# Attention kernel on eight cores: V products in groups of three key blocks, a new spread of the maximum units, two more blocks summed by TensorE

## The chip, the cores and the metric

The program runs on the eight cores of one Trainium2 chip. Four cores work on each of the two images, two in each of two roles: cores 0, 2, 4 and 6 have the long role with the global attention and last about 1842 us, cores 1, 3, 5 and 7 have the short window attention and last about 578 us. The metric is the device time of the slowest core in microseconds (us). In the texts PE is TensorE, DVE VectorE, ACT ScalarE, POOL GpSimd and SP SyncE.

## The reference

Only the global ("lofi") attention of the first layer is touched by the change. Cut to that:

```python
N = Hx * Wx                                                  # 9216 queries
q = (x.reshape(Bx, N, C) @ Wl_q).reshape(Bx, N, L_HEADS, HEAD_DIM).transpose(0, 2, 1, 3)
xp = x.reshape(Bx, Hx // WS, WS, Wx // WS, WS, C).mean(axis=(2, 4))
M = Hx // WS * (Wx // WS)                                    # 2304 keys
kv = (xp.reshape(Bx, M, C) @ Wl_kv).reshape(Bx, M, 2, L_HEADS, HEAD_DIM).transpose(2, 0, 3, 1, 4)
attn = jnp.einsum('bhnd,bhmd->bhnm', q, kv[0]) * SCALE
attn = jax.nn.softmax(attn, axis=-1)
out = jnp.einsum('bhnm,bhmd->bhnd', attn, kv[1])
```

There are 6 heads of 32 channels. Around it stand a group norm, a window attention on the other channels, the output projections with a residual, and a second layer with a separable 5x5 convolution of shifted channels; none of these is changed.

## The kernel before

The global attention is `global_attention` (L783). Its work is cut into 36 tiles (`TILES`): 6 heads times 6 chunks of 1536 queries. The 2304 keys of a head are 18 blocks of 128. A block of scores is keys by queries (128 x 1536) and is made in 3 units of 512 queries, so a tile has 54 score units. Two blocks are a pair; a tile has 9 pairs.

For each tile every engine runs its own list of instructions in the order written, and semaphores tie the lists together:

- PE, `max_unit` (L977): scores of 128 queries against 1024 keys into one of two slots of `max_ps` (two matmuls of 512 columns, or four of 256). They serve only to find each query's maximum, about a tile and a half ahead of its use. 27 units make a tile. A unit waits until DVE has read the slot two units back (`max_read`).
- DVE, `read_unit` (L1169) reduces each slot to maxima (L1181); after the 27th unit `split_max` (L1183) forms the f16 halves that SP moves into `q_ring` as two further rows of the queries.
- PE, `scores` (L996): one score unit into one of three banks of `score_ps` (L1005). It waits until ACT has drained the unit three back (`drained`).
- ACT, `exp` (L1056) writes the exponentials into `probs`, a ring of 14 blocks. It waits for the unit to be filled and, once per pair, for the ring place to be free (`adds_done`).
- PE, `weigh` (L1008): V times the exponentials of a pair, 4 quarters of 384 queries per block, into `out_ps` (L1016). It runs two pairs behind the scores (`PV_LAG`).
- POOL, `join` (L1103) issues a DMA that adds the odd block of a pair onto the even one; `add` (L1109) adds the joined pairs up in `prob_sum` (L1122); `divide` (L1124) makes `o_norm` from output and reciprocal (L1130).
- PE, `fold` (L1020): ones times `prob_sum`, the sums over the 128 keys of a block, into a score bank (L1028), in pair 5 of the next tile. ACT copies it out (`move_sum`, L1080), DVE transposes and inverts it (`turn`, `invert`, `turn_back`), ACT spreads it in between (`spread`, L1085). ACT also copies the output out of `out_ps` (`move_out`, L1072).

The order on PE is written out in the loop at L1036: per pair the V product of two pairs ago, in pair 5 the fold, and then six score units with a maximum unit after units 0, 2, 4 (and 5 where four are due; in the first three tiles one pair in three has a fourth). The two V products of the last pairs of a tile fall into the next tile. In the last tile only 6 pairs are added by POOL and DMA, and PE sums the other 6 blocks in the fold at the end.

```python
for i in range(PER_PAIR):
    scores(t, PER_PAIR * pair + i)
    if i in (0, 2, 4, 5) and due:
        max_unit(due.pop(0))
```

## Time and profile before

| | |
|---|---|
| median of 3 runs | 1844.26 us (1842.53 to 1844.73) |
| the profiled execution, its own time | 1845.93 us |
| its span on the slowest core (core 4) | 1844.1 us |
| spans of cores 0, 2, 6 | 1841.6, 1842.2, 1841.8 us |
| mean granted TensorE clock of cores 0, 2, 4, 6 | 0.963 to 0.965 of full speed |
| global attention, first maximum unit to last sum copied out | 231 to 1734 us of the span |

The span is counted from the first to the last instruction of the core; the execution's own time is 1.8 us longer. The global attention fills four fifths of the span. Of the shares of busy time only those of a stretch inside it say something on its tiles. PE's busy time is modelled from the starts of pipelined matmuls, so the starts are the thing to read: from one matmul's start to the next.

### The profile page before, as it was taken

What the parts mean: (1) busy time and instruction counts of PE and PEld (TensorE: products, weight loads), DVE (VectorE), ACT (ScalarE), POOL (GpSimd) and SP (SyncE); (2) the same over time, 40 slices, a digit from 0 to 9 for tenths busy, and PEclk for the clock granted to TensorE, in tenths of its full rate; (3) what the DMA queues carried; (4) which work ended last, traced back from release to release, by engine and by line L of the source; (5) the groups of instructions that cost most, each with busy time, mean ns of one, the idle gap of its engine ahead of it and who ended that gap; (6) DMA issues with size and microseconds to landing.
All of it is one profiled execution on the core that took longest, in us unless ns stands there. A gap on an engine that the chain in (4) does not pass through costs nothing. (4 is left out here: it accounts for less than half of the span.)

```text
span 1844.1 us, 27816 instructions; the slowest of 8 cores (577.9 to 1844.1 us)
## 1 busy us (share of the span) xinstructions
PE 1641.7 (89%) x10762; PEld 623.9 (34%) x10762; DVE 1443.4 (78%) x1546; ACT 1177.7 (64%) x2196; POOL 1396.5 (76%) x678
## 2 busy tenths in 40 slices
PE   0287689999999999999999999999999999998467
PEld 0154413333333333333333333333333333332147
DVE  7777587888888888888888888888888888881184
ACT  1244306677777777777777777777777777767452
POOL 3244205889898999989999989999998999889530
PEclk9999859999999999999999999999999999999878
DMA  9654307899999999999999999999999999999587
GB/s 295 211 156 152 100 20 148 169 182 193 193 191 199 197 191 193 192 195 198 196 187 194 197 201 195 191 185 192 205 197 193 189 191 187 203 195 197 114 236 154
DMA packets 110309, 339.94 MB, mean 184 GB/s; under 512 B 48602, under 2 KB 55546, under 8 KB 108922
## 3 DMA queue, kind: packets, MB, share of 16 engines
q0 software_dynamic: 46224, 252.47, 70.3%
q1 hardware_dynamic: 63722, 84.74, 15.9%
q8 instruction: 87, 1.43, 0.3%
q10 hardware_dynamic: 224, 0.88, 0.1%
q14 instruction: 52, 0.43, 0.1%
HBM read 59.72 MB, written 25.88 MB: 46 GB/s over the span
## 5 line engine op out<-in xcount | busy, mean ns | idle before, releaser
L1181 DVE TENSOR_REDUCE part_max<-max_ps 128x1 f32<-128x1024 f32 (+1 forms) x972 | 1132.8, 1217 | 228.9 <-PE max_ps L992 225.9
L1065 ACT ACTIVATE probs<-score_ps 128x512 f32<-128x512 f32 x1944 | 1027.4, 607 | 383.0 <-PE score_ps L1005 298.4
L1122 POOL TENSOR_TENSOR prob_sum<-prob_sum,probs 128x1536 f32<-128x1536 f32 x249 | 979.7, 3934 | 5.0 <-DMA probs<-probs 4.6
L1005 PE MATMUL score_ps<-q_ring,k_ring 98*128 98x512 f16 x1944 | 639.8, 382 | 14.1 <-DMA q_ring<-maxima 6.2
L992 PE MATMUL max_ps<-k_ring,q_ring 96*128 96x512 f16 (+1 forms) x2160 | 599.6, 368 | 25.6 <-DMA q_ring<-q_parts 10.4
L1107 POOL DMA_DIRECT2D probs<-probs x321 | 376.3, 1177 | 179.1 <-PE out_ps L1016 154.5
L1016 PE MATMUL out_ps<-probs,v_ring 128*32 128x384 f32 x5184 | 486.3, 493 | 8.1 <-ACT out_sb L1072 8.1
L1005 PEld LDWEIGHTS score_ps<-q_ring,k_ring 98*128 98x128 f16 x1944 | 187.0, 97 | 460.2 <-ACT probs L1065 268.7
L992 PEld LDWEIGHTS max_ps<-k_ring,q_ring 96*128 96x128 f16 x2160 | 183.7, 98 | 266.0 <-DVE part_max L1181 137.4
L1016 PEld LDWEIGHTS out_ps<-probs,v_ring 128*32 128x32 f32 x5184 | 138.3, 109 | 267.8 <-issue 140.5
L1122 POOL TENSOR_TENSOR prob_sum<-probs 128x1536 f32<-128x1536 f32 x36 | 132.2, 3672 | 22.0 <-issue 22.0
L715 POOL TENSOR_TENSOR lxl<-lxn,lxh 128x1536 f16<-128x1536 f32 x18 | 58.0, 3236 | 81.6 <-ACT lxh L691 81.6
L648 PE MATMUL lring_ps<-lxh,wh 128*96 128x512 f16 x108 | 45.8, 424 | 42.8 <-issue 23.3
L1080 ACT ACTIVATE sum_sb<-score_ps 128x384 f32<-128x384 f32 x36 | 17.6, 490 | 62.3 <-PE score_ps L1028 62.3
L1156 DVE STREAM_TRANSPOSE sum_t<-sum_sb 128x384 f32<-128x384 f32 x36 | 20.5, 568 | 46.7 <-ACT sum_sb L1080 46.7
L1130 POOL TENSOR_TENSOR o_norm<-out_sb,recip 128x384 f32<-128x384 f32 x36 | 48.5, 1349 | 8.2 <-DVE recip L1167 8.2
L246 PE MATMUL g_ps<-mean_sq,to_g 128*32 128x2 f32 x6 | 0.5, 192 | 58.3 <-DVE mean_sq L201 58.3
L691 ACT CAST lxh<-lxn 128x1536 f16<-128x1536 f32 x18 | 26.3, 1468 | 31.5 <-DVE lxn L264 31.5
L648 PE MATMUL lring_ps<-lxl,wh 128*96 128x512 f16 x108 | 45.2, 418 | 0.0
L648 PE MATMUL lring_ps<-lxh,wl 128*96 128x512 f16 x108 | 45.1, 418 | 0.0
L264 DVE TENSOR_SCALAR lxn<-x_ring,mean_rstd 128x768 f32<-128x768 f32 x36 | 39.2, 1135 | 6.5 <-PEq L291 6.5
L762 DVE SCALAR_TENSOR_TENSOR q_st<-lring_ps,q_st 96x512 f16<-96x512 f32 x36 | 24.5, 683 | 20.9 <-ACT q_st L677 20.9
(138 smaller groups left out, 766.9 us busy)
## 6 DMA issues: line engine op xcount, KB each, us to landing
probs<-probs POOLq DMA_DIRECT2D x321, 768.0 KB, 7.8
pieces<-x SPq DMA_DIRECT2D x9, 1536.0 KB, 20.8
x_ring<-x SPq DMA_DIRECT2D x18, 768.0 KB, 7.3
q_ring<-q_parts SPq DMA_DIRECT2D x108, 96.0 KB, 6.3
q_parts<-q_st SPq DMA_DIRECT2D x24, 288.0 KB, 3.1
attention_out<-o_norm SPq DMA_DIRECT2D x36, 192.0 KB
att_late<-attention_out SPq DMA_DIRECT2D x4, 1152.0 KB, 19.3
xb<-x_mine SPq DMA_DIRECT2D x6, 576.0 KB, 21.5
```

The lines of the kernel that those rows point to most:

```text
L264: last = nc.vector.tensor_scalar(dst[:, dy], src[:, dy], mean_rstd[:, ct, 0:1], mean_rstd[:, ct, 1:2], ALU.subtract, ALU.mult)
L648: last = nc.tensor.matmul(ring_ps[0:M, bank, 0:width], (wh, wl)[a][:, ct, col + mt * M:col + (mt + 1) * M], moving, start=m == 0, stop=m = ...
L691: nc.scalar.copy(xh[:, s % 2, ct, :], xn[:, ct, :]).then_inc(xh_done, 1)
L715: nc.gpsimd.tensor_tensor(xl[:, s % 2, ct, :], xn[:, ct, :], xh[:, s % 2, ct, :], ALU.subtract).then_inc(xl_done, 1)
L992: last = nc.tensor.matmul(max_ps[:, g % MAX_SLOTS, to:to + n], q_ring[0:3 * D, t % SLOTS, qb * LANES:(qb + 1) * LANES], k_ring[0:3 * D, t ...
L1005: nc.tensor.matmul(score_ps[:, n % SCORE_BANKS, :], k_ring[0:3 * D + 2, t // CHUNKS % 2, kb * LANES:(kb + 1) * LANES], q_ring[0:3 * D + 2, ...
L1016: last = nc.tensor.matmul(out_ps[quarter * D:(quarter + 1) * D, 0:QUARTER], v_ring[:, t // CHUNKS % 2, kb * D:(kb + 1) * D], slot(t, kb)[: ...
L1065: nc.scalar.activation(probs[:, kb % RING, at:at + BANK], score_ps[:, n % SCORE_BANKS, :], ACT.Exp, scale=SCALE).then_inc(drained, 1)
L1107: pool.dma_start(slot(t, 2 * pair), slot(t, 2 * pair + 1), accum_op=ALU.add).then_inc(paired[turn % 3], 16)
L1122: nc.gpsimd.tensor_tensor(whole, first, slot(t, 2 * pair), ALU.add).then_inc(adds_done, 1)
L1130: nc.gpsimd.tensor_tensor(o_norm[:, :], out_sb[:, t % 2, :], recip[:, :], ALU.mult).then_inc(o_ready, 1)
L1181: nc.vector.tensor_reduce(out, src, AX.X, ALU.max).then_inc(max_read, 1)
```

## The change

The unit of the order on PE becomes three blocks (a triple, 9 score units; 6 triples per tile) where it was two. The V products of triple k stand after the third score unit of triple k+1 (`WEIGH_AT` = 3), so six groups of three blocks per tile take the place of nine groups of two. The maximum units stand after score units 0, 3, 5, 7 of a triple and, in odd triples (in the first three tiles in all), also after unit 2: four and five in turn, 27 per tile as before.

Blocks 16 and 17 of every tile are no longer joined and added: POOL issues 8 joins and 7 adds per tile where it issued 9 and 8, and PE sums the two blocks with `ones` in the fold ahead of `prob_sum` (three block sums where there was one). The fold stands behind the V products of triple 3. ACT's wait for the ring places of those two blocks becomes a wait for the fold. POOL's list is written out anew; the division of tile t moves from tile t+1 to tile t+2, and SP's saving of it with it. In the last tile POOL adds only 4 pairs; PE sums the other 10 blocks into `max_ps`, which is free by then, each triple's behind its V products, and `prob_sum` at the end.

The core of the diff:

```diff
-    PV_LAG = 2
-    FOLD_PAIR = 5
-    FOLD_UNIT = PER_PAIR * FOLD_PAIR
-    MOVE_OUT_AFTER, SPREAD_AFTER = 9, 44
-    TURN_AT, BACK_AT = 6, 7
-    DIVIDE_PAIR = 6
-    JOIN_LEAD = 2
-    LAST_ADDED = 6
+    WEIGH_AT = 3
+    FOLD_TRIPLE = 3
+    FOLD_UNIT = PER_TRIPLE * FOLD_TRIPLE + WEIGH_AT
+    MOVE_OUT_AFTER, SPREAD_AFTER = 4, 50
+    TURN_AT, BACK_AT = 4, 5
+    ADDED, LAST_ADDED = PAIRS - 1, 4
...
+        def max_after(t, u):
+
+            triple, i = u // PER_TRIPLE, u % PER_TRIPLE
+            return i in (0, 3, 5, 7) or i == 2 and (triple % 2 == 1 or t < CATCH_UP)
...
+            def sum_quarters(to, part, first, stop):
+                for quarter in range(4):
+                    last = nc.tensor.matmul(to[quarter * D:(quarter + 1) * D, :], ones[:, :],
+                                            part[:, quarter * QUARTER:(quarter + 1) * QUARTER], start=first, stop=stop)
+                return last
 
             def fold(t):
                 n = fold_turn(t)
 
-                pe.wait_ge(adds_done, (PAIRS - 1) * t + pairs_added(t) - 1)
                 pe.wait_ge(drained, n - SCORE_BANKS + 1)
...
+                for kb in summed_by_pe(t):
+                    sum_quarters(score_ps[:, n % SCORE_BANKS, 0:QUARTER], slot(t, kb), kb == summed_by_pe(t)[0], False)
+                pe.wait_ge(adds_done, (ADDED - 1) * (t + 1))
+                sum_quarters(score_ps[:, n % SCORE_BANKS, 0:QUARTER], prob_sum[:, t % 2, :], False, True).then_inc(filled, 1)
...
+                    for triple in range(TRIPLES):
+                        due = list(max_units(t, triple))
+                        for i in range(PER_TRIPLE):
+                            if i == WEIGH_AT and triple > 0:
+                                weigh(t, triple - 1)
+                                if t == TILES - 1:
+                                    sum_last(triple - 1)
+                            elif i == WEIGH_AT and t > 0:
+                                weigh(t - 1, TRIPLES - 1)
+                            if i == WEIGH_AT and triple == FOLD_TRIPLE and t > 0:
+                                fold(t - 1)
+                            scores(t, PER_TRIPLE * triple + i)
+                            if max_after(t, PER_TRIPLE * triple + i) and due:
+                                max_unit(due.pop(0))
...
-                    act.wait_ge(adds_done, adds_through(old // KB, old % KB // 2))
+                    if old % KB in summed_by_pe(0):
+                        act.wait_ge(filled, fold_turn(old // KB) + 1)
+                    else:
+                        act.wait_ge(adds_done, adds_through(old // KB, old % KB // 2))
...
+                    join(t, 0)
+                    if t > 0:
+                        add(t - 1, 6)
+                        add(t - 1, 7)
+                    if t > 1:
+                        divide(t - 2)
+                    join(t, 1)
+                    join(t, 2)
+                    join(t, 3)
+                    add(t, 1)
+                    add(t, 2)
+                    if t < TILES - 1:
+                        join(t, 4)
...
```

On PE, inside a tile in the middle of the attention, before: one pair that ends in the fold. `out_ps` rows are V products, `score_ps<-q_ring` rows score units, `max_ps` rows a maximum unit each, `score_ps<-prob_sum` the fold.

```order
L1016 MATMUL out_ps<-probs,v_ring 32x384 x8
L1005 MATMUL score_ps<-q_ring,k_ring 128x512
L992 MATMUL max_ps<-k_ring,q_ring 128x256 x4
L1005 MATMUL score_ps<-q_ring,k_ring 128x512 x2
L992 MATMUL max_ps<-k_ring,q_ring 128x512 x2
L1005 MATMUL score_ps<-q_ring,k_ring 128x512 x2
L992 MATMUL max_ps<-k_ring,q_ring 128x512 x2
L1005 MATMUL score_ps<-q_ring,k_ring 128x512
L1016 MATMUL out_ps<-probs,v_ring 32x384 x8
L1028 MATMUL score_ps<-prob_sum,ones 32x384 x4
```

The same place on PE after the change, from one group of V products to the next, with five maximum units between, and the fold behind the second.

```order
L1021 MATMUL out_ps<-probs,v_ring 32x384 x12
L1010 MATMUL score_ps<-q_ring,k_ring 128x512
L997 MATMUL max_ps<-k_ring,q_ring 128x512 x2
L1010 MATMUL score_ps<-q_ring,k_ring 128x512 x2
L997 MATMUL max_ps<-k_ring,q_ring 128x512 x2
L1010 MATMUL score_ps<-q_ring,k_ring 128x512 x2
L997 MATMUL max_ps<-k_ring,q_ring 128x256 x4
L1010 MATMUL score_ps<-q_ring,k_ring 128x512 x2
L997 MATMUL max_ps<-k_ring,q_ring 128x512 x2
L1010 MATMUL score_ps<-q_ring,k_ring 128x512 x2
L997 MATMUL max_ps<-k_ring,q_ring 128x512 x2
L1021 MATMUL out_ps<-probs,v_ring 32x384 x12
```

Between two V products stood six score units and three maximum units; now stand nine and five there (in every other stretch nine and four, the last row pair before the V products then being two score units), and what is behind them is this:

```order
L1021 MATMUL out_ps<-probs,v_ring 32x384 x12
L1027 MATMUL score_ps<-probs,ones 32x384 x8
L1027 MATMUL score_ps<-prob_sum,ones 32x384 x4
L1010 MATMUL score_ps<-q_ring,k_ring 128x512
L997 MATMUL max_ps<-k_ring,q_ring 128x512 x2
```

The fold has grown from 4 matmuls to 12, in one piece with the V products.

On POOL a tile before, from the joins of pairs 2 and 3 to the division (`DMA` rows are joins, `prob_sum` rows adds, `o_norm` the division):

```order
L1107 DMA probs<-probs 128x1536 x2
L1122 TENSOR_TENSOR prob_sum<-probs 128x1536
L1107 DMA probs<-probs 128x1536
L1122 TENSOR_TENSOR prob_sum<-prob_sum,probs 128x1536
L1107 DMA probs<-probs 128x1536
L1122 TENSOR_TENSOR prob_sum<-prob_sum,probs 128x1536
L1107 DMA probs<-probs 128x1536
L1122 TENSOR_TENSOR prob_sum<-prob_sum,probs 128x1536
L1130 TENSOR_TENSOR o_norm<-out_sb,recip 128x384
```

A whole tile of POOL after the change, from the join of its first pair on:

```order
L1138 DMA probs<-probs 128x1536
L1153 TENSOR_TENSOR prob_sum<-prob_sum,probs 128x1536 x2
L1161 TENSOR_TENSOR o_norm<-out_sb,recip 128x384
L1138 DMA probs<-probs 128x1536 x3
L1153 TENSOR_TENSOR prob_sum<-probs 128x1536
L1153 TENSOR_TENSOR prob_sum<-prob_sum,probs 128x1536
L1138 DMA probs<-probs 128x1536 x2
L1153 TENSOR_TENSOR prob_sum<-prob_sum,probs 128x1536
L1138 DMA probs<-probs 128x1536
L1153 TENSOR_TENSOR prob_sum<-prob_sum,probs 128x1536
L1138 DMA probs<-probs 128x1536
L1153 TENSOR_TENSOR prob_sum<-prob_sum,probs 128x1536
```

Joins and adds no longer alternate: the first join of a tile stands ahead of the last two adds of the tile before, then come the division and three joins in a row.

## Rows read from the trace of the kernel before

**Rows 1.** The page's part 1, share of the whole span.
```profile
PE 1641.7 (89%) x10762; PEld 623.9 (34%) x10762; DVE 1443.4 (78%) x1546; ACT 1177.7 (64%) x2196; POOL 1396.5 (76%) x678
```
**Rows 2.** Busy time by engine, 100 us inside the attention; last granted clock, DMA share.
```profile
core 4: us, PE busy (x) PEld busy (x) DVE busy (x) ACT busy (x) POOL busy (x), PEclk, DMA share, GB/s
...
1000.00:1100.00 100.00, 98.94 (x669) 34.07 (x666) 83.31 (x83) 74.12 (x144) 92.13 (x46) 1.00 0.97 197
```
**Rows 3.** Timeline of PE, one pair: start, us, what, count, idle before.
```profile
1041.30 1.50 PE L1016 MATMUL out_ps<-probs,v_ring 128*32 128x384 f32 x16
1042.73 0.39 PE L1005 MATMUL score_ps<-q_ring,k_ring 98*128 98x512 f16 x1
1042.96 0.60 PE L992 MATMUL max_ps<-k_ring,q_ring 96*128 96x512 f16 x2
1043.40 0.59 PE L1005 MATMUL score_ps<-q_ring,k_ring 98*128 98x512 f16 x2
1043.83 0.59 PE L992 MATMUL max_ps<-k_ring,q_ring 96*128 96x512 f16 x2
1044.26 0.60 PE L1005 MATMUL score_ps<-q_ring,k_ring 98*128 98x512 f16 x2
1044.88 0.61 PE L992 MATMUL max_ps<-k_ring,q_ring 96*128 96x512 f16 x2
1045.32 0.38 PE L1005 MATMUL score_ps<-q_ring,k_ring 98*128 98x512 f16 x1
1045.63 1.50 PE L1016 MATMUL out_ps<-probs,v_ring 128*32 128x384 f32 x16
```
**Rows 4.** Timeline of DVE, the same pair.
```profile
1043.59 3.49 DVE L1181 TENSOR_REDUCE part_max<-max_ps 128x1 f32<-128x1024 f32 x3 [0.84 <-PE max_ps L992]
```
**Rows 5.** Timeline of PE, a pair of tile 2 with four maximum units.
```profile
390.63 0.39 PE L1005 MATMUL score_ps<-q_ring,k_ring 98*128 98x512 f16 x1
...
393.90 0.60 PE L992 MATMUL max_ps<-k_ring,q_ring 96*128 96x512 f16 x2 [0.31 <-DVE part_max L1181]
394.43 1.50 PE L1016 MATMUL out_ps<-probs,v_ring 128*32 128x384 f32 x16
395.86 0.39 PE L1005 MATMUL score_ps<-q_ring,k_ring 98*128 98x512 f16 x1
```
**Rows 6.** Groups by line, 400 to 1600 us: count, busy, mean ns, idle before.
```profile
L1181 DVE TENSOR_REDUCE part_max<-max_ps 128x1 f32<-128x1024 f32 (+1 forms) x813 | 947.3, 1217 | 190.0 <-PE max_ps L992 187.2
L1122 POOL TENSOR_TENSOR prob_sum<-prob_sum,probs 128x1536 f32<-128x1536 f32 x211 | 832.1, 3943 | 4.7 <-DMA probs<-probs 4.6
```
**Rows 7.** Timeline of PE, folds of tiles 2, 18 and 32 and what is around.
```profile
426.33 0.83 PE L1028 MATMUL score_ps<-prob_sum,ones 128*32 128x384 f32 x8
...
1060.33 0.39 PE L1005 MATMUL score_ps<-q_ring,k_ring 98*128 98x512 f16 x1
...
1063.23 1.50 PE L1016 MATMUL out_ps<-probs,v_ring 128*32 128x384 f32 x16
1064.55 0.83 PE L1028 MATMUL score_ps<-prob_sum,ones 128*32 128x384 f32 x8
1065.31 0.39 PE L1005 MATMUL score_ps<-q_ring,k_ring 98*128 98x512 f16 x1
...
1623.27 0.85 PE L1028 MATMUL score_ps<-prob_sum,ones 128*32 128x384 f32 x8
```
**Rows 8.** Timeline of PE, the first V product of a tile.
```profile
1010.37 1.50 PE L1016 MATMUL out_ps<-probs,v_ring 128*32 128x384 f32 x16 [0.21 <-ACT out_sb L1072]
```
**Rows 9.** Timeline of ACT, the pair of rows 3, and a spread in the last tile.
```profile
1043.22 3.15 ACT L1065 ACTIVATE probs<-score_ps 128x512 f32<-128x512 f32 x6 [1.18 <-POOL prob_sum L1122]
...
1716.61 0.53 ACT L1085 ACTIVATE recip_t<-sum_t 128x384 f32<-128x384 f32 x1
```
**Rows 10.** Timeline of POOL, one idle time per tile.
```profile
1025.18 0.85 POOL L1107 DMA_DIRECT2D probs<-probs  x1 [2.85 <-PE out_ps L1016]
```
**Rows 11.** Timeline of PE, the last V products and the last fold.
```profile
1717.11 1.50 PE L1016 MATMUL out_ps<-probs,v_ring 128*32 128x384 f32 x16
...
1720.98 2.79 PE L1016 MATMUL out_ps<-probs,v_ring 128*32 128x384 f32 x32
1727.09 0.85 PE L1028 MATMUL score_ps<-prob_sum,ones 128*32 128x384 f32 x8 [3.33 <-POOL prob_sum L1122]
```
**Rows 12.** Timeline of ACT, the last sum copied out.
```profile
1733.57 0.49 ACT L1080 ACTIVATE sum_sb<-score_ps 128x384 f32<-128x384 f32 x1 [9.25 <-PE score_ps L1028]
```
**Rows 13.** Waits from 1636 to 1745 us: total, times, longest.
```profile
PEld score_ps L1028 <- POOL prob_sum L1122: 6.4, 2, 4.0
```
**Rows 14.** Line L1193, in `split_max`: duration ns min/median/max.
```profile
L1193 DVE TENSOR_SCALAR max_split<-max_rows x36: 180/181/3124, 264.4 to 1663.7; 128x32 f16<-128x32 f32 x36
```

More of the change, by code:

```diff
@@ L1006, in scores, with weigh @@
                                  q_ring[0:3 * D + 2, t % SLOTS, at:at + BANK], start=True, stop=True).then_inc(filled, 1)
-            def weigh(t, pair):
-                pe.wait_ge(drained, exps_for(t, pair))
-                if pair == 0 and t > 0:
+            def weigh(t, triple):
+                pe.wait_ge(drained, exps_for(t, triple))
+                if triple == 0 and t > 0:
                     pe.wait_ge(out_moved, t)
-                for kb in (2 * pair, 2 * pair + 1):
+                for kb in range(3 * triple, 3 * triple + 3):
                     for quarter in range(4):
@@ L1080, in move_sum, with move_last_sum @@
                 nc.scalar.activation(sum_sb[:, :], score_ps[:, n % SCORE_BANKS, 0:QUARTER], ACT.Copy).then_inc(drained, 1)
+            def move_last_sum():
+                act.wait_ge(last_summed, 1)
+                act.wait_ge(inv_step, INV * (TILES - 1))
+                nc.scalar.activation(sum_sb[:, :], max_ps[:, 0, 0:QUARTER], ACT.Copy).then_inc(last_moved, 1)
             def spread(t):
@@ L1097, in _ @@
                 move_out(TILES - 1)
-                move_sum(TILES - 1)
+                move_last_sum()
                 spread(TILES - 1)
@@ L1134, in _ @@
                 for t in range(TILES):
-                    for pair in range(pairs_added(t)):
-                        join(t, pair)
-                        if pair > JOIN_LEAD:
-                            add(t, pair - JOIN_LEAD)
-                        if pair < JOIN_LEAD and t > 0:
-                            add(t - 1, PAIRS - JOIN_LEAD + pair)
-                        if pair == DIVIDE_PAIR and t > 0:
-                            divide(t - 1)
-                for pair in range(LAST_ADDED - JOIN_LEAD, LAST_ADDED):
-                    add(TILES - 1, pair)
+                    join(t, 0)
+                    if t > 0:
+                        add(t - 1, 6)
+                        add(t - 1, 7)
+                    if t > 1:
+                        divide(t - 2)
[6 more added lines that the diff above has]
+                        join(t, 4)
+                        join(t, 5)
+                        add(t, 3)
+                        join(t, 6)
+                        add(t, 4)
+                        join(t, 7)
+                        add(t, 5)
+                add(TILES - 1, 3)
                 divide(TILES - 2)
@@ L1206, in _ @@
                 for t in range(TILES):
-                    for pair in range(PAIRS):
-                        for g in max_units(t, pair):
+                    for triple in range(TRIPLES):
+                        for g in max_units(t, triple):
                             read_unit(g)
```

101 lines of the change are left out of this document (48 added, 53 removed).

## The prediction

> **What bounds the kernel now.** I read the page's part 1 first: POOL, DVE and PE are all busy for over three quarters of the span [rows 1], and that decides nothing. The busy times of a stretch inside the attention come next: PE 98.9 of 100 us at full granted clock (2.4 GHz), POOL 92, DVE 83, and the DMA engines 0.97 [rows 2]. Three of these could be the bound, so I went to the timeline and followed one pair along PE [rows 3] with DVE beside it [rows 4]. Folds 2 and 32 are 1196.94 us apart over 30 tiles [rows 7]: 39.90 us per tile. Seven of the nine pairs of a tile last 4.33 us from V product to V product [rows 3], one 4.98 because the fold is in it (1060.33 to 1065.31, [rows 7]), and what is left of 39.90, 4.61, is the one in which the first V product of a tile waits for the output's copy [rows 8]. So regular a beat is the beat of a loop, and it can be written down link by link. DVE reads the first slot (1.22 us, [rows 6]); the third unit's matmuls wait for that read and start 0.06 behind it, at 1044.88, though PE could have started them at 1044.69; a matmul pair and a score lead to the V products (0.44 + 0.31); these take 1.43 until the next score; the first maximum unit follows 0.23 later; DVE reads it 0.63 after that [rows 3, 4]. 1.22 + 0.06 + 0.44 + 0.31 + 1.43 + 0.23 + 0.63 = 4.32. The bound is this loop of PE and DVE through two slots of `max_ps`. While PE is in the V products DVE runs dry for 0.84 us per pair [rows 4]; while DVE reads, PE is held. The same rule fits a pair of tile 2 with a fourth unit: 5.23 us, the fourth held for another read [rows 5].
>
> **The change part by part, in a tile in the middle.** Where PE has four or five units between two V products, each read takes 1.14 from start to start ((3.49 - 1.22)/2, [rows 4]) and PE brings a unit every 0.87 (1043.83 - 1042.96, [rows 3]). So from the third unit on each waits for the slot two back, and the loop goes through more reads.
>
> - *V products of three blocks* take 2.08 until the next score. The trace has that length: two blocks and the fold's one block sum, 1063.23 to 1065.31 [rows 7].
> - *Triples with five units*: three reads end to end 2 x 1.14 + 1.22 = 3.49, then 0.06, the fifth unit to the V products 0.53 (393.90 to 394.43, [rows 5]), 2.08, 0.23, 0.63: 7.02 us.
> - *Triples with four units*: two reads 1.14 + 1.22 = 2.36, then 0.06, the fourth unit 0.44, two scores 0.22 + 0.31, 2.08, 0.23, 0.63: 6.33 us.
> - Three of each: 40.05 us. Nine old pairs without the fold and the copy are 9 x 4.33 = 38.97. Three changes between V products and scores fewer save 3 x 0.22 ([rows 3]: 1.43 + 0.31 less two blocks of 0.65 and a score of 0.22), but the waits for reads grow by more: 1.08 us per tile on balance.
> - *Fold*: three block sums of 0.65 instead of one (4.98 - 4.33 = 0.65, [rows 7]): 1.95 us. Nothing hides them. They lie on PE in one piece with V products, where DVE already is dry, so they lengthen the loop in full.
> - *Output copy*: the V product that waited for it [rows 8] now comes a triple later; this wait goes, and the copy behind the fifth exponential of a tile ends before the reads let PE go on: 0.
> - *Spread behind unit 50*: 0.53 us on ACT [rows 9] in the middle of nine exponentials. Six exponentials take 3.15 there [rows 9], about 0.5 each; with 0.53 more, the seventh score unit of that triple waits for the exponential three back 0.4 us, of which 0.2 fall where PE would have waited for DVE. 0.2.
> - *`split_max`, `turn`, `turn_back`* now stand between two reads inside a stretch. They delay reads that PE waits for only behind the V products, where DVE has 1.3 to 1.7 us of slack by the same sums (7.02 less five reads, 6.33 less four): 0.
> - *POOL and DMA*: one add (3.94 us, [rows 6]) and one join fewer per tile. POOL is not in the loop: it waits 2.85 us for PE once per tile [rows 10]. 0 gain. The new order puts the first join of a tile, which waits for the V products of triple 0, ahead of the last two adds of the tile before. By the loop these products are done some 10.6 us into the tile; join, two adds of 3.94 end near 19.2; the fold needs them at about 25.6, ACT the ring place of blocks 12 and 13 at 19.3, which the first of them frees at 15.2. 4 us to spare: 0.
>
> The tile: 40.05 + 1.95 + 0.2 = 42.2 us against 39.90, so 2.3 us more.
>
> Here a rule bears on `split_max`. Its TENSOR_SCALAR has a median of 181 ns over the 36 tiles and a longest of 3124 [rows 14]. The Trainium skill, page "SBUF — State Buffer", section "Who interferes with whom", says that a VectorE `tensor_scalar` may take both ports, and then waits until a GpSimd instruction under way has ended; the long row agrees. What it would do here is the second rival.
>
> **The whole sum**, against the profiled execution's 1845.9 us. Tiles 3 to 32: 30 x 2.3 = 69. Tile 33 and what follows the attention: 0. Tiles 0 to 2: all six triples have five units. Three extra units cost 3 x (7.02 - 6.33) = 2.1 where three cost 3 x (5.23 - 4.33) = 2.7 before: 1.7 more per tile, 5 in all. Tiles 34 and 35, mostly without maximum units: an old pair is 3.87 there (1717.11 to 1720.98, [rows 11]); a triple adds three exponentials of 0.5 and a block of 0.65, 6.0, against 1.5 pairs, 5.8: 9 x 0.2 = 1.8. Two folds 2.6. Seven block sums in line in the last tile 4.6. The tail, last V products to the last sum copied, was 12.6 (1720.98 to 1733.57, [rows 11, 12]) with a wait of 3.3 for POOL; now it is the wait for the last exponential 1.1, three blocks, three sums and `prob_sum` 4.5, and 0.35: 6 us, 6.6 less. Other waits for POOL in these tiles, the 2.4 beside the longest [rows 13], and somewhat less before scores, go: -4. Ends: 1.8 + 2.6 + 4.6 - 6.6 - 4 = -1.6. Sum 69 + 5 - 1.6 = +72: 1918 for an execution such as the profiled one, which is 1.7 above the median of the runs; predicted 1916 us.
>
> Bounds of what the rows do not settle: the loops may be off by 0.05 each (0.3 per tile, 10 us); the spread costs 0 to 0.4 (6 us either way); the ends are good to 5 us. That makes 1895 to 1935 for this case.
>
> **Rivals.**
>
> - *POOL and DMA set the beat, and PE's waits only show them.* For it: 92 and 0.97 [rows 2], and ACT's wait that names POOL [rows 9]. Against: the constant beat, and POOL's idle time [rows 10]. Then a tile falls to what PE needs without waits for reads: before, 39.90 less 9 waits of 0.19 and the copy's 0.3 = 37.9; three changes fewer and two sums more, 37.9 - 0.7 + 1.3 = 38.5, 1.4 less: 31 x -1.4 - 2 = -45, 1799 us. Chance 0.07.
> - *The port*: `split_max` moves to another place in POOL's cycle and meets an add in each tile. Then the reads behind it come 2.9 us later [rows 14]; the slack behind a fold triple, 1.3 + 1.95, takes most beside the 0.9 that `split_max` lasts, and about 0.6 us per tile is left: 31 x 0.6 = 19, 1935 us. Chance 0.08.
> - *POOL's new order comes late*: if joins land late enough that add 6 misses ACT's ring wait, each us beyond the 4 to spare is a us per tile; with 2 beyond, +62, 1978 us. Against: joins wait for little now, and one fewer is on the queues. Chance 0.04.
> - *About no change*: half of the reads' waits vanish and the sums overlap with the V products by a third or so. The fold shows no such overlap [rows 7]. Within a few us of 1844; chance 0.03.
>
> **How the numbers follow.** The forecast has 0.78; its own range is 1895 to 1935, and the port's case lies at its upper edge. The lower end goes down to 1888 for a part of the reads' waits that I count double. Faster by over 0.2% (3.7 us, about what a measurement can tell from none): the first rival, 0.07. Within 0.2%: 0.03. Slower: 0.90.
>
> **What would show each step.** From V product to V product 7.02 and 6.33 in turn; 8.97 where the fold is; 12 quarter sums of the fold in 1.95 us; folds 42.2 us apart. DVE dry for 1.3 and 1.7 us per V product, and mean 1217 ns per read unchanged. No wait of a V product for the output's copy. More waiting of POOL for PE, no wait of the fold for `prob_sum`. The last sum copied some 6 us behind the last V products' start. Wrong would be a tile under 40 us, or idle time of PE that names POOL or DMA.

## The result and the profile after

The changed kernel takes 1924.1 us (median of 4 executions, 1921.51 to 1956.97) against 1844.49 (4 executions): 1.0415 times the kernel before, 95% interval [1.037, 1.046]. It is slower by 80 us; 1916 was forecast, in a range of 1888 to 1936. In some executions the cores of one die show a lower clock and last longer, as cores 4 and 6 do in the profiled one (up to 1955 us); the ratios leave such executions out, and so do the times of the first run below (two of its four). The kernel after is read on core 0, which lasted 1919.5 us at a clock of 0.963, and set against core 4 before, 1844.1.

Busy time by engine in the stretch of [rows 2], in the same columns:

```profile
core 0: us, PE busy (x) PEld busy (x) DVE busy (x) ACT busy (x) POOL busy (x), PEclk, DMA share, GB/s
...
1000.00:1100.00 100.00, 97.59 (x661) 33.96 (x659) 79.01 (x80) 70.88 (x140) 74.81 (x37) 1.00 0.83 168
```

PEld stands near the same figure; all others are less busy than in [rows 2]: PE 97.6 in place of 98.9, POOL 75 in place of 92, the DMA engines 0.83 in place of 0.97, DVE 79 in place of 83. A kernel that is slower while every engine has more idle time is held by waits, not by work. The timeline of PE shows where (start, us, what, count); it answers to [rows 3, 7]:

```profile
1045.78 2.14 PE L1021 MATMUL out_ps<-probs,v_ring 128*32 128x384 f32 x24
...
1050.00 0.61 PE L997 MATMUL max_ps<-k_ring,q_ring 96*128 96x256 f16 x4
...
1051.17 0.60 PE L997 MATMUL max_ps<-k_ring,q_ring 96*128 96x512 f16 x2
...
1052.80 2.14 PE L1021 MATMUL out_ps<-probs,v_ring 128*32 128x384 f32 x24
...
1059.11 2.14 PE L1021 MATMUL out_ps<-probs,v_ring 128*32 128x384 f32 x24
...
1066.13 2.14 PE L1021 MATMUL out_ps<-probs,v_ring 128*32 128x384 f32 x24
1068.09 1.47 PE L1027 MATMUL score_ps<-probs,ones 128*32 128x384 f32 x16
1069.38 0.83 PE L1027 MATMUL score_ps<-prob_sum,ones 128*32 128x384 f32 x8
1070.14 0.39 PE L1010 MATMUL score_ps<-q_ring,k_ring 98*128 98x512 f16 x1
...
1074.38 2.14 PE L1021 MATMUL out_ps<-probs,v_ring 128*32 128x384 f32 x24
```

From V product to V product: 7.02 (1045.78 to 1052.80, five maximum units), 6.31 (four), 7.02 (five), and 8.25 with the fold (1066.13 to 1074.38). Within a triple the later maximum units start 1.1 to 1.2 apart (1050.00, 1051.17) though PE could bring one every 0.87. DVE beside it, answering to [rows 4]:

```profile
1048.72 5.75 DVE L1225 TENSOR_REDUCE part_max<-max_ps 128x1 f32<-128x1024 f32 x5 [1.40 <-PE max_ps L997]
1055.73 4.62 DVE L1225 TENSOR_REDUCE part_max<-max_ps 128x1 f32<-128x1024 f32 x4 [1.26 <-PE max_ps L997]
1062.05 3.49 DVE L1225 TENSOR_REDUCE part_max<-max_ps 128x1 f32<-128x1024 f32 x3 [1.70 <-PE max_ps L997]
...
1066.04 0.18 DVE L1237 TENSOR_SCALAR max_split<-max_rows 128x32 f16<-128x32 f32 x1
```

Five reads end to end, dry for 1.26 us while PE is in the V products; four reads, dry for 1.70. PE waits for DVE, then DVE for PE, in turn, once per triple. Groups by line from 400 to 1600 us, answering to [rows 6]:

```profile
L1225 DVE TENSOR_REDUCE part_max<-max_ps 128x1 f32<-128x1024 f32 (+1 forms) x772 | 894.2, 1214 | 253.0 <-PE max_ps L997 253.0
...
L1138 POOL DMA_DIRECT2D probs<-probs x228 | 201.1, 950 | 207.8 <-PE out_ps L1021 207.7
```

A read is as long as before (1214 ns); DVE's idle time ahead of reads rose from 190.0 to 253.0 us although there are fewer tiles in the stretch. POOL's joins now wait 207.7 us for PE.

The folds of tiles 2 and 32 in the timeline of PE give the tile, as [rows 7] did before:

```profile
437.87 0.83 PE L1027 MATMUL score_ps<-prob_sum,ones 128*32 128x384 f32 x8
...
1700.88 0.83 PE L1027 MATMUL score_ps<-prob_sum,ones 128*32 128x384 f32 x8
```

1263.01 / 30 = 42.10 us per tile, against 39.90. The 75.4 us between the two spans fall so, by the first score unit of each tile: tiles 0 to 2 +8.8 (46.8, 51.0, 44.1 in place of 46.6, 43.8, 42.7); tiles 3 to 32 +66; tile 33 -0.2; tile 34 -1.6; tile 35 to the last sum copied out +3.1; all the rest -0.9. The middle is as forecast. Two places are not, tile 1 and the ends. For the ends core 4 is not the best measure of before: from tile 33 to the last sum its four long cores took 130.2, 131.3, 132.4 (core 4) and 131.3 us, and tile 34 took 39.6 on the other three, as after. Against their mean of 131.3 the kernel after, 133.7 on cores 0 and 2, has lost 2.4 us there.

Tile 1, on DVE, POOL and PE:

```profile
349.95 2.04 DVE L1237 TENSOR_SCALAR max_split<-max_rows 128x32 f16<-128x32 f32 x1
...
352.13 3.57 DVE L1225 TENSOR_REDUCE part_max<-max_ps 128x1 f32<-128x1024 f32 x3
```
```profile
348.53 3.42 POOL L1153 TENSOR_TENSOR prob_sum<-prob_sum,probs 128x1536 f32<-128x1536 f32 x1
```
```profile
317.94 0.41 PE L1010 MATMUL score_ps<-q_ring,k_ring 98*128 98x512 f16 x1 [4.56 <-DMA q_ring<-maxima]
...
353.41 1.04 PE L997 MATMUL max_ps<-k_ring,q_ring 96*128 96x512 f16 x2 [2.86 <-DVE part_max L1225]
354.38 4.07 PE L1021 MATMUL out_ps<-probs,v_ring 128*32 128x384 f32 x24
```

`split_max`'s first instruction lasts 2.04 us instead of 0.18 and ends at 351.99, 0.04 behind the end of POOL's add (348.53 + 3.42 = 351.95). The next read starts behind it, PE's maximum unit waits 2.86 us for that read, and the V product behind this idle time takes 4.07 instead of 2.14: from 354 to 359 us the granted clock is 0.50. From V product to V product this triple lasts 12.15 and the next 9.30; in tile 2 they last 8.95 and 7.01. Ahead of its first score tile 1 waits 4.56 us for its maxima, where 2.58 was waited before; that lies in the 46.8 of tile 0.

The last tile: PE, the granted clock of the stretch, and the last sum on ACT.

```profile
1759.27 3.48 PE L1021 MATMUL out_ps<-probs,v_ring 128*32 128x384 f32 x24
...
1778.81 3.84 PE L1021 MATMUL out_ps<-probs,v_ring 128*32 128x384 f32 x24
...
1802.10 1.37 PE L1010 MATMUL score_ps<-q_ring,k_ring 98*128 98x512 f16 x3 [0.32 <-ACT probs L1090]
1804.94 2.14 PE L1021 MATMUL out_ps<-probs,v_ring 128*32 128x384 f32 x24 [1.48 <-ACT probs L1090]
```
```profile
1778.00:1783.00 5.00, 4.90 (x34) 1.74 (x38) 0.00 (x0) 1.90 (x4) 2.18 (x3) 0.66 0.87 171
```
```profile
1809.73 0.49 ACT L1111 ACTIVATE sum_sb<-max_ps 128x384 f32<-128x384 f32 x1 [2.09 <-PE max_ps L1027]
```

From the end of the last scores (1802.10 + 1.37 = 1803.47) to the last sum 6.26 us pass, about the 6 that were forecast (4.79 of them from the start of the last V products). But two V products take 3.48 and 3.84 us instead of 2.14. The stretch of the second has a granted clock of 0.66, so that part of it ran at 1.2 GHz. 1.34 + 1.70 = 3.0 us that nothing in the sum stood for. Before, core 4 had one such product in this tile (2.79 for 1.50 at 1687.22) and core 0 none.

### The profile page after: what moved, and what is told of

Read it like the earlier page. It is cut to its first block and busy times, and to the rows that moved or that the text cites. A ratio compares the mean times of both kernels' runs of the same rounds, so it can differ in the third digit from the quotient of the medians.

```text
span 1955.2 us, 28853 instructions; the slowest of 8 cores (581.1 to 1955.2 us)
## 1 busy us (share of the span) xinstructions
PE 1742.9 (89%) x11354; PEld 658.8 (34%) x11354; DVE 1426.7 (73%) x1546; ACT 1172.9 (60%) x2196; POOL 1235.8 (63%) x604
## 5 line engine op out<-in xcount | busy, mean ns | idle before, releaser
L1153 POOL TENSOR_TENSOR prob_sum<-prob_sum,probs 128x1536 f32<-128x1536 f32 x212 | 773.7, 3649 | 60.4 <-DMA probs<-probs 54.1
L997 PE MATMUL max_ps<-k_ring,q_ring 96*128 96x512 f16 (+1 forms) x2160 | 617.3, 377 | 37.5 <-DVE part_max L1225 11.5
L1138 POOL DMA_DIRECT2D probs<-probs x284 | 249.0, 938 | 385.0 <-PE out_ps L1021 363.6
L997 PEld LDWEIGHTS max_ps<-k_ring,q_ring 96*128 96x128 f16 x2160 | 177.6, 99 | 308.5 <-DVE part_max L1225 191.1
L1021 PEld LDWEIGHTS out_ps<-probs,v_ring 128*32 128x32 f32 x5184 | 150.5, 113 | 270.1 <-issue 189.6
L1153 POOL TENSOR_TENSOR prob_sum<-probs 128x1536 f32<-128x1536 f32 x36 | 125.9, 3498 | 22.4 <-issue 22.4
L1027 PE MATMUL score_ps<-probs,ones 128*32 128x384 f32 x560 | 53.6, 502 | 0.0
L1161 POOL TENSOR_TENSOR o_norm<-out_sb,recip 128x384 f32<-128x384 f32 x36 | 35.9, 997 | 17.4 <-DVE recip L1211 17.4
L1211 DVE STREAM_TRANSPOSE recip<-recip_t 128x384 f32<-128x384 f32 x36 | 20.5, 568 | 34.2 <-ACT recip_t L1116 34.2
```

The lines of the kernel that those rows point to most:

```text
L997: last = nc.tensor.matmul(max_ps[:, g % MAX_SLOTS, to:to + n], q_ring[0:3 * D, t % SLOTS, qb * LANES:(qb + 1) * LANES], k_ring[0:3 * D, t ...
L1021: last = nc.tensor.matmul(out_ps[quarter * D:(quarter + 1) * D, 0:QUARTER], v_ring[:, t // CHUNKS % 2, kb * D:(kb + 1) * D], slot(t, kb)[: ...
L1027: last = nc.tensor.matmul(to[quarter * D:(quarter + 1) * D, :], ones[:, :], part[:, quarter * QUARTER:(quarter + 1) * QUARTER], start=firs ...
L1138: pool.dma_start(slot(t, 2 * pair), slot(t, 2 * pair + 1), accum_op=ALU.add).then_inc(paired[turn % 4], 16)
L1153: nc.gpsimd.tensor_tensor(whole, first, slot(t, 2 * pair), ALU.add).then_inc(adds_done, 1)
L1161: nc.gpsimd.tensor_tensor(o_norm[:, :], out_sb[:, t % 2, :], recip[:, :], ALU.mult).then_inc(o_ready, 1)
```

## The experiments

The theory from here on is the prediction's: the tile is set by rounds of PE and DVE through the two max slots, with the fold in a row behind them; POOL, DMA and ACT lie beneath. The rivals: POOL and DMA set the beat; ACT's three score banks set it; the port does, by which an instruction of POOL holds up `split_max`. Expectations are quoted as they were written before each run. Times are medians, ratios those to the kernel before run beside.

**Undoing or doing one part.** *The two sums alone, in the kernel before* (blocks 16 and 17 summed in the fold, pairs kept):

```diff
-    LAST_ADDED = 6
+    LAST_ADDED, ADDED = 6, PAIRS - 1
...
-            return LAST_ADDED if t == TILES - 1 else PAIRS
+            return LAST_ADDED if t == TILES - 1 else ADDED
...
-                turn = PAIRS * t + pair
-                pool.wait_ge(pv_done, turn + 1)
+                turn = ADDED * t + pair
+                pool.wait_ge(pv_done, PAIRS * t + pair + 1)
```

> The kernel before with one part of the change: pairs and their order stay, but PE sums blocks 16 and 17 in the fold and POOL does 8 joins and 7 adds per tile. Loop theory (PE and DVE through the two slots set the beat, the fold lies on PE in full): the pair with the fold grows from 4.98 to 6.27 us, the tile from 39.88 to 41.2; 34 folds x 1.29 = +44, less 2 to 5 us of waits for POOL in the last tiles: 1883 to 1888 us. Rival 1 (POOL and DMA set the beat before): below 1844, since POOL loses 4.6 us per tile. Rival 2 (the added sums are partly hidden): 1850 to 1870.

Measured: 1881.8 and 1884.9 us. Its fold on PE:

```profile
1006.03 1.50 PE L1016 MATMUL out_ps<-probs,v_ring 128*32 128x384 f32 x16
1007.35 0.83 PE L1028 MATMUL score_ps<-prob_sum,ones 128*32 128x384 f32 x8
1007.99 1.47 PE L1028 MATMUL score_ps<-probs,ones 128*32 128x384 f32 x16
...
1012.29 1.50 PE L1016 MATMUL out_ps<-probs,v_ring 128*32 128x384 f32 x16
```

6.26 us from V product to V product where 4.97 stood before: the 1.3 us of two block sums appear in full, with POOL relieved of a ninth of its work and nothing gained from that. POOL and DMA did not set the beat.

*The other part: triples, with all nine pairs summed by POOL.* First in the changed kernel's POOL order, with one join and one add more:

```diff
-    ADDED, LAST_ADDED = PAIRS - 1, 4
+    ADDED, LAST_ADDED = PAIRS, 4
...
                         add(t - 1, 7)
+                        add(t - 1, 8)
...
+                        join(t, 8)
```

> The changed kernel with that part undone: triples stay, POOL joins and adds all nine pairs, the fold is one block sum. Loop theory: the triple with the fold falls from 8.95 to 7.66 us, the tile from 42.10 to 40.8; 34 x -1.29 = -44: 1880 us, and with the run above the two parts add up (before, pairs with sums, triples without, both). Rival (POOL cannot keep up with nine pairs in this order, since the first join of a tile stands ahead of the last adds): waits of the fold or of exponentials for POOL, above 1890 us.

Measured: 1961.69 us, ratio 1.0628 [1.0607, 1.0649]. The theory's 1880 missed by 80. Tiles were irregular, from 40.8 to 46.8 us. I first read this as POOL being out of time; the rows of one tile say more (POOL, then DVE, then PE):

```profile
1028.82 11.24 POOL L1153 TENSOR_TENSOR prob_sum<-prob_sum,probs 128x1536 f32<-128x1536 f32 x3
1040.02 1.00 POOL L1161 TENSOR_TENSOR o_norm<-out_sb,recip 128x384 f32<-128x384 f32 x1
```
```profile
1037.58 2.52 DVE L1239 TENSOR_SCALAR max_split<-max_rows 128x32 f16<-128x32 f32 x1
1040.13 0.93 DVE L1241 SCALAR_TENSOR_TENSOR max_split<-max_rows,max_split 128x32 f16<-128x32 f32 x1
```
```profile
1040.20 0.85 PE L1027 MATMUL score_ps<-prob_sum,ones 128*32 128x384 f32 x8 [0.39 <-POOL prob_sum L1153]
...
1042.25 0.61 PE L997 MATMUL max_ps<-k_ring,q_ring 96*128 96x512 f16 x2 [0.88 <-DVE part_max L1227]
```

Three adds in a row end at 1040.06. The fold waits for the third. And `split_max`, which falls beside them, waits too: its first instruction ends at 1040.10, its second at 1041.06, behind the division that ends at 1041.02. The read behind them is late, and PE waits 0.88 more. Over the 36 tiles (duration min/median/max):

```profile
L1239 DVE TENSOR_SCALAR max_split<-max_rows x36: 181/2200/3187, 264.6 to 1773.8; 128x32 f16<-128x32 f32 x36
L1241 DVE SCALAR_TENSOR_TENSOR max_split<-max_rows,max_split x36: 191/932/942, 264.8 to 1775.1; 128x32 f16<-128x32 f32 x36
```

This is the port's rival, in this kernel in most tiles. How much of the 80 us is the late fold and how much `split_max` isn't separated. Whether it was POOL's order or its amount of work had to be told apart: *the same nine sums, with joins and adds alternating as in the kernel before.*

```diff
-                    join(t, 0)
-                    if t > 0:
-                        add(t - 1, 6)
-                        add(t - 1, 7)
-                        add(t - 1, 8)
...
+                    for pair in range(LAST_ADDED if t == TILES - 1 else ADDED):
+                        join(t, pair)
+                        if pair > 2:
+                            add(t, pair - 2)
+                        if pair < 2 and t > 0:
+                            add(t - 1, ADDED - 2 + pair)
+                        if pair == 1 and t > 1:
+                            divide(t - 2)
```

> The changed kernel with all nine pairs of a tile summed by GpSimd, as in the run at 1961 us, but with GpSimd's joins and adds alternating as in the kernel before (an add stands two joins behind the join of its pair) instead of three adds in a row at the start of a tile. Theory (in that run GpSimd's order was late and not its work): the fold no longer waits for the third add of the row, tiles are regular at 40.05 + 0.65 + 0.2 = 40.9 us, the time is about 1880, and the triples alone cost 1.0 us a tile and the two sums 1.3. Rival (nine joins and adds don't fit into the triples' rhythm in any order, since three blocks are released at a time and the engine idles in between): tiles irregular, above 42, the time at 1920 or more, with the fold or ScalarE waiting for prob_sum.

Measured: 1876.89 us, ratio 1.0156 [1.0134, 1.0178]; nearly all tiles in the middle 40.8 us (core 4). Its fold:

```profile
1039.42 2.14 PE L1021 MATMUL out_ps<-probs,v_ring 128*32 128x384 f32 x24
1041.38 0.83 PE L1027 MATMUL score_ps<-prob_sum,ones 128*32 128x384 f32 x8
```

The fold follows its V products at once; it did not in the run at 1961. The amount of work was no obstacle, the order was. So the change has two prices: triples alone +0.9 us a tile (40.8 against 39.9), the two sums +1.3 (42.1 against 40.8, and 41.2 against 39.9 in pairs). They add up.

*The changed kernel with that POOL order and its two sums on PE* (the loop of the diff above, `ADDED` = `PAIRS - 1`):

> The changed kernel, its two sums on TensorE kept, with GpSimd's joins and adds alternating. Theory (what the first tiles cost beyond the forecast comes from GpSimd's new order, which puts an add beside split_max in tile 1; in the run with nine sums in alternation tile 1 took 44.1 us): tile 1 falls from 51.0 to 45-46 us, the tiles in the middle stay at 42.1, the time is 5 to 7 us lower, 1917-1919. Rival 1 (tile 1 is long because of the triples' first maxima, whatever GpSimd's order is): tile 1 at 50 or more, 1922-1926. Rival 2 (the port in the middle of the attention: in the new order split_max meets an add or the division in each tile): its first instruction has a median of over 1 us, the tile is at 43 or more, the time at 1945 or more.

Measured: 1921.19 us, ratio 1.0412 [1.0396, 1.0427]. Tile 1 fell from 51.0 to 45.3, the middle stayed at 42.1: the place was right. The median is 3 lower than that of the changed kernel and not 5 to 7, and the intervals of the two ratios overlap: a gain in the whole time isn't shown. On core 0 some of it was lost at the end: five V products of the last two tiles are at 3.4 us or more, two of them:

```profile
1775.08 3.83 PE L1021 MATMUL out_ps<-probs,v_ring 128*32 128x384 f32 x24
1785.37 3.84 PE L1021 MATMUL out_ps<-probs,v_ring 128*32 128x384 f32 x24
```

From tile 33 to the last sum it took 138.5 us. Core 2 of the same execution has two such products, took 133.7 there, and ends at 1913.7, 4.8 below core 2 of the changed kernel. And the wait was not abolished but moved: in tile 0 the first instruction of `split_max` lasts 3.40 us, at a smaller price (tile 0 takes 47.1 for 46.8).

*The last tile alone, in the kernel before* (four pairs added by POOL, ten blocks summed behind their V products in a max bank):

```diff
-    LAST_ADDED = 6
+    LAST_ADDED = 4
...
                     weigh(TILES - 1, pair)
-                fold(TILES - 1)
+                    sum_last(pair)
+                fold_last()
```

> The kernel before with one part of the change alone: in the last tile GpSimd sums four pairs instead of six, and TensorE sums the other ten blocks in line behind their V products in a max bank. Theory (as the prediction reckoned it): the three inline pairs inside the tile cost 1.3 us each of which 0.8 lies in TensorE's waits for exponentials, 1.5 us; the last sum is copied 6 to 7 us behind the last V products' start instead of 12.6; 4 to 5 us faster, 1839-1841. Rival (the inline sums push scores, and with them the last exponentials, back by as much as the tail gives, as the two last tiles of the changed kernel together suggest, which came out 1.5 longer and not 1.6 shorter): 1843-1847.

Measured: 1841.92 us of 12 executions against 1846.0 of 18, ratio 0.999 [0.9969, 1.0012]: the medians differ by 4.1 as expected, but the interval of the ratio still holds no change. The traces are clearer (last V products on PE and last sum on ACT, core 4; before, [rows 11, 12]):

```profile
1724.62 1.50 PE L1017 MATMUL out_ps<-probs,v_ring 128*32 128x384 f32 x16
...
1730.70 0.49 ACT L1107 ACTIVATE sum_sb<-max_ps 128x384 f32<-128x384 f32 x1 [1.45 <-PE max_ps L1035]
```

6.1 us from the last V products to the last sum instead of 12.6. From tile 33 to the last sum the four long cores took 126.8 to 128.1 us, 127.4 in the mean, 3.9 less than before. So in the traces, one execution of each kernel, the theory holds and the rival falls: the inline sums gain, though the whole time is too noisy to show it. What the changed kernel lost in its last tile came with the triples, where two V products ran long; on the long cores of this kernel none did.

**The loop and its slots.** *Reads half as long, in both kernels.* DVE reads only half of each slot, so that the maxima leave out half of the keys; all else is done in full:

```diff
-                    out, src = part_max[:, qb, r % FULL:r % FULL + 1], max_ps[:, g % MAX_SLOTS, :]
+                    out, src = part_max[:, qb, r % FULL:r % FULL + 1], max_ps[:, g % MAX_SLOTS, 0:WIDE // 2]
...
```

> The changed kernel with DVE reading only half of the columns of each slot, so that the maxima are over half of the keys; PE, ACT and POOL do all of their work. Loop theory: reads of about 0.6 us from start to start no longer hold PE; what is left per triple is PE's own 6.30 (five units) and 5.96 (four units, where ACT's loop is the longer one), the tile 3 x 12.26 + 1.95 + 0.2 = 38.9 instead of 42.1; 33 x -3.2: 1818 us, faster than before. Rival (POOL or DMA are next at 40 to 41 us per tile): 1860 to 1890 us. Rival (reads are not what holds PE): no change.

> The kernel before, in which each read takes only the first half of its max slot: it leaves out half of the keys of every maximum, while TensorE still computes them all. Theory (the loop of TensorE and VectorE through two slots sets the pair at 4.32 us, and nothing lies close beneath): with reads of about 0.65 instead of 1.22 us the pair falls to TensorE's own work of some 4.1, the tile from 39.9 to about 38, the time to 1765-1785. Rival 1 (GpSimd's adds and the DMA of the probabilities lie just beneath, as the triples with all nine sums on GpSimd suggested): the tile stays at 39 or more, 1810-1840, with TensorE waiting on ScalarE for scores and ScalarE on GpSimd or the probabilities for its buffers. Rival 2 (ScalarE's exponentials hold the pair at 4.3 just as well): no change, 1835-1845, with the idle time of the weight loads moved from max <- DVE to score <- ACT.

Measured: the changed kernel 1863.41 (ratio 1.0087 [1.0063, 1.0112]), the kernel before 1790.75 (0.9711 [0.9694, 0.9729]). Shorter reads on DVE give 61 and 54 us, so the reads are in the loop of both; the tiles are 40.5 and 38.3. Pairs then reach PE's own work, 4.13 us each, with everything else near its limit too:

```profile
1000.00:1100.00 100.00, 98.66 (x695) 35.68 (x697) 56.37 (x88) 76.56 (x148) 94.39 (x47) 1.00 1.00 204
```

That answers the first rival: POOL and DMA did not set 39.9, yet at 38.3 they are full, and some tiles of this run last 39.2 to 39.7. The triples missed the expected 1818. What holds them there is, by the trace, ACT (waits of the weight loads from 900 to 1300 us: total, times, longest; the changed kernel, then half reads, and in it one wait of PE and one triple on ACT):

```profile
PEld score_ps L1010 <- ACT probs L1090: 35.2, 115, 0.4
```
```profile
PEld score_ps L1010 <- ACT probs L1090: 74.9, 256, 0.4
```
```profile
1006.96 0.38 PE L1010 MATMUL score_ps<-q_ring,k_ring 98*128 98x512 f16 x1 [0.43 <-ACT probs L1090]
```
```profile
1017.62 4.62 ACT L1090 ACTIVATE probs<-score_ps 128x512 f32<-128x512 f32 x9 [1.90 <-PE score_ps L1010]
```

The wait for score banks doubles as the wait for reads goes. Nine scores follow each other between two V products here where six did, through the same three banks; ACT works off its nine exponentials without a pause, and idles 1.90 us beside the V products. The total alone proves little: the pairs with half reads show 89.1 us of this wait in the same stretch and yet run at PE's own pace. No run shortens the exponentials, so this cause is read from the rows and not tested.

*Another spread in the changed kernel*, to see whether the waits for reads can be avoided by order:

```diff
-            return i in (0, 3, 5, 7) or i == 2 and (triple % 2 == 1 or t < CATCH_UP)
+            if t >= CATCH_UP and triple % 2 == 0:
+                return i in (1, 3, 5, 7)
+            return i in (0, 2, 3, 5, 7)
```

> The changed kernel with the unit that follows score unit 0 of an even triple moved behind score unit 1, from tile 3 on. Loop theory: the four-unit triple loses one score of the way from its last read to the V products, 6.32 to 6.11 us; 3 per tile, 31 tiles: -20 us, 1904 us. Rival (ACT's three score banks hold PE there, a loop of nine exponentials and the V products of 5.96 us plus what stands outside it): no change, 1924 us.

Measured: 1926.35, ratio 1.0446 [1.0425, 1.0466]; no gain. From 900 to 1300 us the weight loads of maximum units wait less for DVE (43.8 to 35.0 us), those of scores more for ACT:

```profile
PEld score_ps L1012 <- ACT probs L1092: 46.7, 162, 0.4
```

A shift of units within a triple changes which of the two waits PE meets.

*Four slots of 512 in place of two of 1024*, each with its own wait and read, the same work:

```diff
-                if g >= MAX_SLOTS:
-                    pe.wait_ge(max_read, g - MAX_SLOTS + 1)
+                    if k % (len(parts) // 2) == 0 and g >= MAX_SLOTS:
+                        pe.wait_ge(max_read, 2 * (g - MAX_SLOTS) + to // BANK + 1)
...
+                for i in range(2):
+                    dve.wait_ge(maxqk_done, 2 * g + i + 1)
+                    half = max_ps[:, g % MAX_SLOTS, i * BANK:(i + 1) * BANK]
```

> The kernel before with its two max slots cut into four halves of 512, each with its own wait and its own read (972 reads of 1024 become 1944 of 512; the work is the same). Theory (the round trip of a slot sets the pair, and it is shorter when TensorE may refill the first half while the second is read): the loop of the pair falls from 4.32 to about 3.95 and TensorE's own work of some 4.1 takes its place; the tile goes from 39.9 to 38-39, the time to 1775-1815. Rival 1 (GpSimd and the DMA lie just beneath): 1815-1840, with no difference from the kernel with half reads. Rival 2 (twice as many reads with their own start and hand-over make VectorE's chain longer): slower than before, 1860-1950, with VectorE without idle time between reads.

> The changed kernel with its max slots cut into four halves of 512 in the same way. Theory (the serial rounds of TensorE and VectorE set the triples at 7.02 and 6.32, less by the half of a read that now lies beside TensorE's next product): five-unit triples fall to about 6.6-6.8, four-unit ones to 6.0-6.2, the tile from 42.1 to about 40.8, the time to 1870-1890. Rival 1 (ScalarE's three score banks hold the triples, as with half reads): not below 1863, and the weight loads for scores wait on ScalarE for 200 us. Rival 2 (the doubled start of reads costs what the overlap gives): 1915-1940.

> The kernel with pairs and four half slots (1807 us) with the last tile's inline sums added. Theory: the two add up, 1800-1804. Rival (the inline sums give nothing): 1805-1810. Both stay about 2% below the kernel before, if the fine slots hold up in more rounds.

Measured: pairs 1807.31 (ratio 0.9768 [0.9743, 0.9793]); triples 1903.34 (1.032 [1.0252, 1.0389]); pairs with the last tile's inline sums 1801.38 (0.9744 [0.9723, 0.9766]). The pair of the first, PE and then DVE:

```profile
1003.18 1.50 PE L1016 MATMUL out_ps<-probs,v_ring 128*32 128x384 f32 x16
...
1007.32 1.50 PE L1016 MATMUL out_ps<-probs,v_ring 128*32 128x384 f32 x16
```
```profile
1005.26 3.68 DVE L1184 TENSOR_REDUCE part_max<-max_ps 128x1 f32<-128x512 f32 x6 [0.46 <-PE max_ps L991]
```

4.14 us, PE's own work again, with all keys read: PE refills a half while DVE reads the other. DVE does 6 reads in the time of 3 and is busier; it is dry for 0.46 us instead of 0.84 [rows 4]. The triples fell from 42.1 to 41.0 us a tile; 40.8 and 1870 to 1890 were expected, so the theory's size was a little large (the profiled execution took 1892.7), and the first rival's floor of 1863 was not reached. For pairs with inline sums, the two intervals overlap; that the 6 us between the medians come from the inline sums isn't settled.

**The port.** *`split_max`'s TENSOR_SCALAR as a two-input instruction:*

```diff
-                nc.vector.tensor_scalar(max_split[:, 0, :], max_rows[:, :], -1.0 / STEP, None, ALU.mult).then_inc(dve_step, 1)
...
+                nc.vector.scalar_tensor_tensor(max_split[:, 0, :], max_rows[:, :], -1.0 / STEP, zeros[:, :], ALU.mult, ALU.add).then_inc(dve_step, 1)
```

> The changed kernel with split_max's TENSOR_SCALAR written as a SCALAR_TENSOR_TENSOR with a tile of zeros, so that the same product is formed by an instruction with two inputs in SBUF. Theory (the TENSOR_SCALAR alone is held by GpSimd's add, and in tile 1 that holds the max slot for 2.86 us and TensorE's next V product starts at a lower clock): all 72 of the two-input kind take about 191 ns, the triple of tile 1 that took 12.14 us takes 7 to 8, and the time is about 5 us lower, 1917-1921. Rival (any small SBUF instruction of VectorE in that place waits for the add): one of them shows about 2 us in tile 1 and the time stays at 1922-1926.

Measured: 1925.61, tile 1 at 51.5 us: the rival. The first instruction of the two (duration min/median/max):

```profile
L1241 DVE SCALAR_TENSOR_TENSOR max_split<-max_rows,zeros x36: 191/193/2053, 263.1 to 1738.7; 128x32 f16<-128x32 f32 x36
```

Its 2053 ns take the place of the 2035 of the TENSOR_SCALAR, and end at 351.02, 0.05 behind an add of POOL (350.97). My theory that only the TENSOR_SCALAR is held fell. The Trainium skill, page "SBUF — State Buffer", section "Who interferes with whom", says that a VectorE instruction with two inputs in SBUF contends with a GpSimd instruction that reads SBUF; these 2053 ns, and the 932 beside the division above, agree. What decides is whether POOL is in an instruction at that moment: in the middle of the changed kernel `split_max` starts its first instruction at 1066.04, 2.5 us after the division ended (1063.51), in a gap of POOL.

## Why the prediction was right, and where it was not

- *The bound.* Right. Shorter reads (61 and 54 us) and finer slots (38 us in pairs) move the time, relieving POOL does not. In the triples another limit lies close beneath, 40.5 us with half reads, which the prediction did not weigh.
- *Triples.* 7.02 and 6.33 forecast, 7.02 and 6.31 measured; DVE dry for 1.26 and 1.70 (1.3 and 1.7). What the triples save in changes between V products and scores is less than what the longer rounds of reads cost: +0.9 us a tile with the fold unchanged.
- *Fold.* 1.95 forecast, 8.25 - 6.31 = 1.94 measured; in pairs 1.3 more than before. But I gave the fold's interval as 8.97: I put it to five units, while four follow it. The triples' sum of a tile isn't touched by that.
- *Output copy, spread, turn, turn_back.* No row of the trace after has a V product waiting for `out_sb`. The triple with the spread takes 6.48 against 6.32, +0.16 (0.2). The transposes lie between reads without a longer interval.
- *POOL and DMA.* No gain, as forecast, and the new order isn't late: from 400 to 1600 us ACT's waits that name POOL are 2.3 us, and the fold has none. The margin is small. In the run at 1961 us, with one join and one add more in the list, the row of adds shown begins 8.85 us ahead of the V products with the fold (10.9 in the changed kernel) and lasts 3.9 us longer, and that triple takes 8.95 against 6.96.
- *The tile.* 42.2 forecast, 42.10 measured; 30 tiles +66 for 69.
- *Tiles 0 to 2: wrong in size*, +8.8 for +5. Where `split_max` meets no add, tiles 1 and 2 cost 1.5 and 1.4 more than before (45.3 and 44.1, alternating order), near my 1.7. The step that failed is "`split_max` ...: 0": tile 1 lost 5.7 us to the new order of POOL (51.0 against 45.3). I had weighed this mechanism as a rival in every tile at 0.6 us; at this length it happened once, for ten times that, since PE's next V product then also starts at the lower clock. For tile 0 I counted 1.7 with a fold that it does not have; it came out 0.2 longer.
- *The ends: wrong in sign*, +2.4 against the mean of the long cores (+1.3 against core 4) for -1.6. The tail of 6 us (6.26) came, and the part alone gave 3.9 in pairs. The -4 for waits for POOL that go was taken too high, since tile 34 takes 39.66 as it did on three of the four cores before. And the last tile's triples were under-sized: I had counted all V products at 2.4 GHz, and two took 3.0 us more. Of these errors the runs size the second; the rest of the difference isn't traced to a row.
- *The rivals.* "POOL and DMA set the beat" fell. The port and the late POOL order are real mechanisms: both are in the run at 1961 us, and the changed kernel avoids them in the middle (the port by 2.5 us).

The errors partly cancel, which is luck: +3.8 in the first tiles and +2.9 at the ends (against core 4) stand beside -2.7 in the middle and -0.9 in the rest, and the spans of core 0 and core 4 differ by 75.4 where the sum was 72. The median came out 8 us above the forecast. 3.4 of that is the sum. The rest lies in which executions are set side by side: I took off 1.7 because the profiled one before was above its median, while core 0 after, 1919.5 and the 1.8 between span and time, is 2.8 below the median of 1924.1 (in the execution at 1924.46 the long cores took 1919.1 to 1922.7 us, and the slowest one counts).

## What to carry to other kernels

When two engines hand work through two slots, write down the round trip; larger groups on the first engine lengthen the time in which the second is dry; here smaller slots or shorter reads brought time back (2.3% in the pairs by halving the slots, with the same work). Take an edit that relieves an idle engine and loads the busy one at its full price. And check small SBUF instructions on DVE against POOL's list: which order POOL works in decided 85 us between two kernels with the same work.

## What the hardware showed that I had not expected

- Two-input instructions on DVE wait for POOL like a TENSOR_SCALAR: 932 ns median instead of 191 beside a division, 2053 at most beside an add.
- With maximum units gone in the last tiles, single V products ran at 3.8 us instead of 2.14 though PE was busy for most of the time (9.2 of 10 us in 1770 to 1780 at a granted clock of 0.83, alternating order, core 0). The long cores of the kernels with triples had two to six V products of over 3 us in the last three tiles, those of the kernels with pairs at most two of over 2.5 (instead of 1.50) and mostly none; what in the triples brings this on isn't shown.
- A read of 512 columns takes 681 ns (pairs with four slots) and one of 1024 1217 (the kernel before), so halving it costs little: (3.68 - 0.68) / 5 = 0.60 us from start to start against 1.14.
